# A post-norm decoder layer in one program: GpSimd's weight pieces at other places of attention, and a final chain in another order

## The chip, the cores and the metric

The kernel runs on one core of a Trainium2 chip. The metric is the device time of one execution in microseconds; the median of three runs of the kernel before is 773.63. A core has five instruction streams that run side by side and meet at semaphores: TensorE (PE; PEld is its weight load), VectorE (DVE), ScalarE (ACT), GpSimd (POOL) and SyncE (SP), which here only issues DMAs. ACT and POOL issue some DMAs too.

## What is computed

One decoder layer on 4 sequences of 512 rows with 256 columns, in float32. Three sublayers follow each other, each added to its input and normalized:

```
x = layernorm(x + attn(x))              one head, causal, B, S, D = 4, 512, 256
x = layernorm(x + xattn(x, ctx, ctx))   16 heads of 16; blocks of 128 rows attend to
                                        themselves and, in a second softmax, to a window
                                        of the neighbouring blocks; both are added
x = layernorm(x + ffn(x))               8 experts, top 2 of a gate, HID = 1024,
                                        plus one shared expert for every row

h = gelu(xf @ w1[e] + b1[e]);  out += combine[:, e] * (h @ w2[e] + b2[e])
```

## The kernel before

The program is written by hand: each engine has its own list of instructions, and the order in the list is the order of the work. Nothing is scheduled by a planner; waits are on semaphores that count.

**Attention.** A body handles one sequence b (of 4): `body(0, True, False)`, a loop over b = 1 and 2, and `body(B - 1, False, True)`. A body on TensorE has two halves of 16 units each (`half`, eight heads per half), the scores of one half beside the probabilities times values of the half before, with the other attention (`glue_and_attention1`) between them and the next projections (`project2`) behind. VectorE takes the maxima of each unit (`mx`, L1319, counted by `a_red`), and after 16 of them a chain of six tiny operations on 128x32 makes `aug` (L1333 to L1341, counted by `aug_ready`), which TensorE turns (`aug_rows`, L1767) before it goes on. GpSimd splits the raw rows into high and low halves (`split`, L540 and L543), adds value biases (`value_rows`, L629), and does parts of the norms (`norm_pow`, `norm_x2`, `keep_x1`, `keep_x2`).

**Weight pieces.** Matrix products are made of float32r halves, so each expert's second weight matrix is cut into a high and a low part ahead of time, during attention. A matrix is two pieces, 16 in all. For each, SP loads raw rows (`raw_piece`), GpSimd cuts them with an addition of zero and a subtraction on 128x1024 (`cut`, L618 and L621, counted by `cuts_set`), and SP sends both parts to a DRAM scratch (`parts_away`, counted by `cut_sent`). There are two places in SBUF, `cut_first` (place 0) and `cut_second` (place 1). The last number of `cut` and the second of `parts_away` is the turn: the same order on both engines. Where a `cut` stands in GpSimd's list, and what it waits for, decides when it runs. Before, bodies 0, 1 and 2 have three pieces each and body 3 has seven.

**Shared expert and routing.** Behind attention VectorE splits the shared weights (`shared_weights`, L1457 and L1077), ScalarE applies Gelu to 256 rows at a time (8 chunks), and the sum of input, bias and shared output is kept in `shared_y` and written to the DRAM array `row_sum` (`kept_rows`, `rows_kept`). The write of the last chunk is issued by ScalarE and counted by `last_kept`. SP's list has, behind the last pieces' sends: the biases b1T, the loads of the first experts, and the write of all rows.

**Expert tiles.** 39 tiles of 128 gathered rows. Per tile TensorE makes hidden rows, ScalarE applies Gelu, VectorE cuts them (`h_split`: `h_hi` L1614 and `h_lo`), TensorE multiplies with the second matrix (its low part, `lo_even` or `lo_odd`, is loaded for each tile), VectorE adds the bias and weighs the rows (`y_sum`: `ysum`, `yw`), and GpSimd adds them into `row_sum` by an indirect DMA (L735), each after the one before has landed. `h_hi` lies over `shared_y`, so the first `h_split` waits until that has been written out.

**The end.** The last three tiles (36 to 38) are not added in DRAM. When the sums of the others have landed, SP loads `row_sum` in eight pieces of 256 rows and GpSimd gathers three sets of rows that belong to the late tiles (`late_base`). For each late tile, TensorE adds rows of the other late tiles by products with 0/1 matrices (`late_sums`, `same`); the tile's own rows are added by VectorE (`late_own`, L1709). Then each piece and each late tile is normalized: `moments` and `bias` on VectorE, `final_pow` on GpSimd, `final_rows` on ScalarE, and is written by SP (pieces) or by GpSimd (late tiles, `late_out`, after all pieces have landed).

## Time and profile before

| what | value |
|---|---|
| median of 3 runs (lowest to highest) | 773.63 us (770.93 to 774.95) |
| profiled execution, its own time | 773.3 us |
| its span, first to last instruction | 771.5 us |
| busy: PE, DVE, ACT, POOL | 707.3, 588.6, 434.5, 315.6 us |
| mean granted TensorE clock | 0.971 of full speed |

The span is some 1.8 us shorter than the time, which also holds what lies before the first and after the last instruction. Times of rows are counted from the start of the span. On the time line attention takes the first 350 us, the shared expert and routing follow to about 480, the expert tiles to about 745, the end to 771.5. A busy share alone says little: each stage has its own limit, and the rows to read are those where one engine waits.

### The profile page before, as it was taken

How to read it: one execution, taken by the hardware profiler on the slowest of the kernel's cores; microseconds unless marked ns; L12 is line 12 of the kernel's file. 1: busy time of each engine (PE TensorE's matmuls, PEld its weight loads, DVE VectorE, ACT ScalarE, POOL GpSimd, SP SyncE). 2: the span in 40 equal slices, each digit the busy share in tenths (PEclk: the TensorE clock that was granted, in tenths of full speed). 3: DMA queues.
4: the chain of work that ended last, by engine and by line, in shares of the span. 5: the costliest groups of instructions: out<-in, count | busy, mean ns of one | idle time of the engine just before them, and what ended most of it. 6: DMA issues, size and time to landing. Idle time of an engine off the chain costs nothing.

```text
span 771.5 us, 17402 instructions
## 1 busy us (share of the span) xinstructions
PE 707.3 (92%) x5326; PEld 597.6 (77%) x5327; DVE 588.6 (76%) x1078; ACT 434.5 (56%) x1005; POOL 315.6 (41%) x228
## 2 busy tenths in 40 slices
PE   7776899999999999889999999899999999999981
PEld 5754767696759676655999998789999999999970
DVE  2759687979797976777579965678888888888875
ACT  1231365536653666356523224688888888888844
POOL 4777042517251727380030011234555444555435
PEclk9989899999999999999999999999999999999995
DMA  9133736182617267722541047996666666666673
GB/s 292 43 101 126 172 110 182 56 192 87 181 54 178 98 202 278 196 93 105 218 161 39 28 191 287 354 291 204 198 188 187 184 197 202 204 198 192 184 228 104
DMA packets 53790, 130.88 MB, mean 170 GB/s; under 512 B 6192, under 2 KB 32816, under 8 KB 46832
## 3 DMA queue, kind: packets, MB, share of 16 engines
q1 hardware_dynamic: 45264, 113.51, 45.7%
q0 software_dynamic: 7344, 10.23, 5.8%
q10 hardware_dynamic: 1136, 6.55, 2.4%
q8 instruction: 26, 0.43, 0.2%
q14 instruction: 20, 0.16, 0.1%
HBM read 95.41 MB, written 34.74 MB: 169 GB/s over the span
## 4 chain that ended last, share of the span: by engine, by line
PE 73%; DVE 13%; DMA 6%; issue 4%; POOL 2%; ACT 1%; ACTq 0%; DVEq 0%; POOLq 0%; SPq 0%
PE ps L300 34%; PE ps L1992 5%; PE ps L2222 4%; PE ps L2226 4%; PE ps L2223 4%; PE ps L2200 4%; PE ps L1966 3%; PE ps L2020 3%; PE ps L1952 2%; PE ps L2014 2%; PE ps L2041 2%; DVE mx L1319 2%; DMA row_sum<-yw,tab_f 2%; PE ps L1748 1%; DMA lo_odd<-w_parts 1%
## 5 line engine op out<-in xcount | busy, mean ns | idle before, releaser
L735 POOL DMA_INDIRECT row_sum<-yw,tab_f x36 | 82.9, 2302 | 118.2 <-DMA row_sum<-yw,tab_f 113.1
L1319 DVE TENSOR_REDUCE mx<-ps 128x4 f32<-128x512 f32 (+1 forms) x128 | 102.7, 818 | 16.9 <-PE ps L1992 15.8
L1006 ACT ACTIVATE hT<-ps,b1T 128x128 f32<-128x128 f32 x312 | 85.0, 384 | 34.0 <-PE ps L2200 34.0
L899 ACT ACTIVATE pT<-ps 128x256 f32<-128x256 f32 x128 | 49.2, 385 | 71.3 <-PE ps L2014 63.5
L2222 PE MATMUL ps<-we_r,h_hi 128*128 x312 | 80.8, 292 | 4.4 <-DVE h_hi L1614 3.9
L712 POOL DMA_INDIRECT xs<-x_rows,tab_f x39 | 41.2, 1055 | 82.3 <-DVE tab_f L1578 57.0
L1992 PE MATMUL ps<-k_stack,q_stack 96*128 96x256 f32 (+1 forms) x256 | 69.3, 352 | 5.0 <-DVE mx L1319 2.7
L1992 PEld LDWEIGHTS ps<-k_stack,q_stack 96*128 96x128 f32 x256 | 38.7, 188 | 32.1 <-issue 18.1
L2222 PEld LDWEIGHTS ps<-we_r,h_hi 128*128 128x128 f32 x312 | 58.9, 189 | 5.5 <-issue 5.5
L902 ACT ACTIVATE pT<-ps 128x256 f32<-128x256 f32 (+1 forms) x128 | 62.3, 487 | 0.1
L300 PE MATMUL ps<-home_even,xT 128*128 128x512 f32 x240 | 61.6, 406 | 0.0
L784 ACT ACTIVATE hp<-ps 128x512 f32<-128x512 f32 x78 | 48.0, 628 | 21.4 <-PE ps L300 21.4
L1077 DVE TENSOR_TENSOR home_even<-we,home_even 128x1024 fp32r<-128x1024 f32 x40 | 47.2, 1222 | 16.6 <-ACT home_even L784 16.5
L300 PE MATMUL ps<-home_odd,xT 128*128 128x512 f32 x228 | 57.7, 402 | 0.0
L1077 DVE TENSOR_TENSOR home_odd<-we,home_odd 128x1024 fp32r<-128x1024 f32 x38 | 44.8, 1222 | 15.8 <-ACT home_odd L784 15.8
L1077 DVE TENSOR_TENSOR h_lo<-hT,h_hi 128x512 fp32r<-128x512 f32 x78 | 54.1, 693 | 2.7
L300 PEld LDWEIGHTS ps<-home_even,xT 128*128 128x128 f32 x240 | 44.2, 191 | 9.5 <-DVE xT L1077 0.2
L948 ACT ACTIVATE h_full<-ps,b1T 128x256 f32<-128x256 f32 x64 | 26.4, 474 | 42.9 <-PE ps L300 42.9
L2226 PE MATMUL ps<-we_r,h_lo 128*128 x312 | 49.9, 281 | 0.0
L300 PE MATMUL ps<-xT_s,ws_s 128*128 128x256 f32 x384 | 48.2, 285 | 0.0
L300 PE MATMUL ps<-ws_s,h_s 128*128 128x256 f32 x384 | 47.8, 284 | 0.4 <-DVE h_s L1077 0.3
L300 PEld LDWEIGHTS ps<-home_odd,xT 128*128 128x128 f32 x228 | 41.4, 188 | 8.5
(288 smaller groups left out, 1731.7 us busy)
## 6 DMA issues: line engine op xcount, KB each, us to landing
lo_even<-w_parts SPq DMA_DIRECT2D x17, 1024.0 KB, 5.2
lo_odd<-w_parts SPq DMA_DIRECT2D x16, 1024.0 KB, 5.1
w_parts<-cut_first SPq DMA_DIRECT2D x10, 1024.0 KB, 6.4
we<-in_w SPq DMA_DIRECT2D x8, 1024.0 KB, 7.1
we_r<-w_parts SPq DMA_DIRECT2D x8, 1024.0 KB, 10.4
k_stack<-k_rows SPq DMA_DIRECT2D x24, 256.0 KB, 4.8
w_parts<-cut_second SPq DMA_DIRECT2D x6, 1024.0 KB, 4.1
cut_first<-in_w SPq DMA_DIRECT2D x10, 512.0 KB, 3.6
```

The lines of the kernel that those rows point to most:

```text
L300: m = nc.tensor.matmul(out, lhs(a), rhs(b), start=first and n == 0, stop=last and n == 2, skip_group_check=check)
L712: pool.indirect_dma_start(out=xs[:, q, :], out_offset=None, in_=x_rows, in_offset=bass.IndirectOffsetOnAxis(ap=rows_of_tile[:, t:t + 1], a ...
L735: pool.indirect_dma_start(out=row_sum, out_offset=bass.IndirectOffsetOnAxis(ap=rows_of_tile[:, t:t + 1], axis=0), in_=yw[:, q, :], in_offs ...
L784: nc.scalar.activation(out, in_, ACT.Copy).then_inc(s[name], 1)
L899: nc.scalar.activation(pT[:, m % 2, u % 2, 0:2 * P], ps[:, bank, 256:512], ACT.Exp, scale=SCALE2)\
L902: nc.scalar.activation(pT[:, m % 2, u % 2, 2 * P:2 * P + w], ps[:, bank + 1, 0:w], ACT.Exp, scale=SCALE2).then_inc(s["b_exp"], 1)
L1006: last = nc.scalar.activation(hT[:, c, :], ps[:, 4 + c // 4, (c % 4) * P:(c % 4 + 1) * P], ACT.Gelu, bias=b1T[:, bass.ds(e * NH + c, 1)])
L1077: nc.vector.tensor_tensor(out, full, hi.bitcast(F), ALU.subtract).then_inc(s[name], 1)
L1319: nc.vector.tensor_reduce(mx[:, i, 2 * p:2 * p + 2, r0:r0 + nb], ps[:, 2 * ((u + flip) % 2):2 * ((u + flip) % 2) + 2, 0:nb * P].rearrange( ...
L1992: m = nc.tensor.matmul(ps[:, 2 * ((u + flip) % 2) + j, 0:nb * P], q_stack[0:96, ha * HALF + PAIRS * j + p, n * P:(n + 1) * P], k_stack[0:9 ...
L2222: nc.tensor.matmul(ps[:, 6, 0:D], h_hi[:, c, :], high_rows(c), start=c == 0, stop=False)
L2226: m = nc.tensor.matmul(ps[:, 6, 0:D], h_lo[:, c, :], high_rows(c), start=False, stop=c == NH - 1)
```

## The change

It does four things.

1. GpSimd's pieces move. Body 0 has two pieces instead of three, and the piece of place 0 stands behind the context split; the loop bodies keep three; body 3 has six; two stand behind the last body, after a wait for the seventh `combine` (`cb_out`). In loop bodies the pieces wait for 7 maxima of the half instead of 8. SP's loads and sends move along, so that each turn keeps its order, and the waits on `cut_sent` get the new counts (9 and 7 for 10 and 6).
2. The last chunk's sum of input and shared output lies in `ysum` instead of `shared_y`. The first `h_split` waits for the writes of the seven other chunks alone; the wait for the last one moves to the first two `y_sum`.
3. In the final chain TensorE adds a late tile's own rows too, with `ident` in place of `same`; `late_own` goes. VectorE's list has another order: `y_sum` of the last tile after three pieces, `bias` of a piece two pieces behind its `moments`.
4. On GpSimd the third late tile's `final_pow` stands ahead of the first `late_out` instead of behind it.

```diff
@@ SP, body @@
-                parts_away(1, 3 * b, b, 1)
+                parts_away(1, 0 if first else 3 * b - 1, b, 1)
                 if last:
                     raw_piece(1, 4, 4, 1)
-                    parts_away(0, 10, 6, 0)
-                    raw_piece(0, 7, 7, 0)
-                    parts_away(1, 11, 4, 1)
+                    parts_away(0, 9, 5, 0)
+                    raw_piece(0, 6, 6, 0)
+                    parts_away(1, 10, 4, 1)
...
                 if last:
-                    parts_away(0, 12, 7, 0)
-                    raw_piece(0, 8, 6, 1)
                     raw_piece(1, 5, 5, 1)
-                    parts_away(0, 13, 6, 1)
-                    raw_piece(0, 9, 7, 1)
+                    parts_away(0, 11, 6, 0)
+                    raw_piece(0, 7, 7, 0)
+                    parts_away(1, 12, 5, 1)
+                    raw_piece(1, 6, 6, 1)
                 else:
-                    parts_away(0, 3 * b + 1, 2 * b, 0)
+                    if first:
+                        raw_piece(0, 0, 0, 0)
+                    else:
+                        parts_away(0, 3 * b, 2 * b - 1, 0)
                     sp.wait_ge(s["v_set"], b + 1)
                     sp.dma_start(c_raw[:, :, :], cT_d[:, bass.ts(nb, S)].rearrange("(k p) t -> p k t", p=P))\
...
                 aug_rows(b, 1)
                 if last:
-                    parts_away(1, 14, 5, 1)
+                    parts_away(0, 13, 7, 0)
+                    raw_piece(0, 8, 7, 1)
+                    parts_away(1, 14, 6, 1)
                     parts_away(0, 15, 7, 1)
 
-            raw_piece(0, 0, 0, 0)
             keys_away(0, 0)
@@ GpSimd, body @@
-                pool.wait_ge(s["a_red"], UNITS * 2 * b + (1 if first or last else UNITS // 2))
-                cut(1, b, 3 * b)
-                cut(0, 2 * b, 3 * b + 1)
+                pool.wait_ge(s["a_red"], UNITS * 2 * b + (1 if first or last else 7))
+                cut(1, b, 0 if first else 3 * b - 1)
+                if not first:
+                    cut(0, 2 * b - 1, 3 * b)
...
-                    cut(0, 2 * b + 1, 3 * b + 2)
+                    cut(0, 2 * b, 1 if first else 3 * b + 1)
                 else:
-                    cut(0, 8, 13)
+                    cut(1, 5, 12)
...
                 else:
-                    cut(1, 5, 14)
-                    cut(0, 9, 15)
+                    cut(0, 7, 13)
...
             body(B - 1, False, True)
+            pool.wait_ge(s["cb_out"], 2 * B - 1)
+            cut(1, 6, 14)
+            cut(0, 8, 15)
             norm_pow(2 * B - 1, 1)
@@ GpSimd, the end @@
             final_pow(PIECES, 1)
             final_pow(PIECES + 1, 1)
+            final_pow(PIECES + 2, 1)
             pool.wait_ge(s["late_step"], 3)
             pool.wait_ge(s["o_sent"], 16 * PIECES)
             late_out(0)
-            final_pow(PIECES + 2, 1)
             late_out(1)
@@ ScalarE, VectorE: the last chunk @@
-                              shared_y[:, 2 * ((CHUNKS - 1) % KEPT):2 * ((CHUNKS - 1) % KEPT) + 2, :]).then_inc(s["last_kept"], 16)
+                              ysum[:, :, :]).then_inc(s["last_kept"], 16)
...
             def kept_rows(c):
+                if c == CHUNKS - 1:
+                    return ysum[:, :, :]
...
                     if not (isinstance(t, int) and t == 0):
                         dve.wait_ge(s["y_ps"], t)
+                    else:
+                        dve.wait_ge(s["kept_out"], 16 * (CHUNKS - 1))
                     for c in range(2):
-                        if isinstance(t, int) and t == 0:
-                            dve.wait_ge(*((s["kept_out"], 16 * (CHUNKS - 1)), (s["last_kept"], 16))[c])
...
                     if free:
                         dve.wait_ge(s["y_out"], t - 1)
+                    else:
+                        dve.wait_ge(s["last_kept"], 16)
@@ VectorE, the end @@
                 moments(0, 2)
-                bias(0, 2)
                 moments(1, 2)
-                moments(2, 2)
-                bias(1, 2)
-                moments(3, 2)
-                bias(2, 2)
-                dve.wait_ge(s["base_in"], 16 * LATE)
-                late_own(0)
-                for c in range(4, PIECES):
+                for c in range(2, PIECES):
                     moments(c, 2)
-                    bias(c - 1, 2)
-                late_own(1)
-                y_sum(BULK + 2, 0, True)
-                bias(PIECES - 1, 2)
-                late_add(late_base[:, 2, :], 2, 1)
-                dve.wait_ge(s["late_sum"], LATE)
+                    bias(c - 2, 2)
+                    if c == 2:
+                        y_sum(BULK + 2, 0, True)
+                        dve.wait_ge(s["base_in"], 16 * LATE)
+                        late_add(late_base[:, 2, :], 2, 1)
+                dve.wait_ge(s["late_sum"], 1)
...
@@ TensorE, late_sums @@
-                late_sums(0, (1, 2))
+                late_sums(0, (0, 1, 2))
                 output(BULK + 2, 0)
-                late_sums(1, (2, 0))
+                late_sums(1, (2, 0, 1))
...
-                    m = nc.tensor.matmul(ps[:, LATE_BANK[i], 0:D], same[:, j, i, :], yw[:, j % 2, :],
+                    m = nc.tensor.matmul(ps[:, LATE_BANK[i], 0:D], ident[:, :] if i == j else same[:, j, i, :], yw[:, j % 2, :],
```

How the instructions stand, at three places. First GpSimd in body 0, from the value rows to the first norm of the loop (c_s is the context's split, X_home the kept rows). Before:

```order
L629 TENSOR_TENSOR v_aug<-c_raw,brow 128x64x16
L618 TENSOR_TENSOR cut_second<-cut_second,zero 128x1024
L621 TENSOR_TENSOR cut_second<-cut_second 128x1024
L618 TENSOR_TENSOR cut_first<-cut_first,zero 128x1024
L621 TENSOR_TENSOR cut_first<-cut_first 128x1024
L540 TENSOR_TENSOR c_s<-c_raw,zero 128x1024
L543 TENSOR_TENSOR c_s<-c_raw,c_s 128x1024
L618 TENSOR_TENSOR cut_first<-cut_first,zero 128x1024
L621 TENSOR_TENSOR cut_first<-cut_first 128x1024
L593 TENSOR_TENSOR rstd<-var_eps,half_pow 128x4
```

and now:

```order
L634 TENSOR_TENSOR v_aug<-c_raw,brow 128x64x16
L623 TENSOR_TENSOR cut_second<-cut_second,zero 128x1024
L626 TENSOR_TENSOR cut_second<-cut_second 128x1024
L545 TENSOR_TENSOR c_s<-c_raw,zero 128x1024
L548 TENSOR_TENSOR c_s<-c_raw,c_s 128x1024
L623 TENSOR_TENSOR cut_first<-cut_first,zero 128x1024
L626 TENSOR_TENSOR cut_first<-cut_first 128x1024
L598 TENSOR_TENSOR rstd<-var_eps,half_pow 128x4
```

One piece of cut_first has left the place ahead of the split. Second, GpSimd in the last body, from the value rows to the norm behind it (the first COPY of X_home is `keep_x2`, which waits for `aug_ready`). Before:

```order
L629 TENSOR_TENSOR v_aug<-c_raw,brow 128x64x16
L618 TENSOR_TENSOR cut_first<-cut_first,zero 128x1024
L621 TENSOR_TENSOR cut_first<-cut_first 128x1024
L593 TENSOR_TENSOR rstd<-var_eps,half_pow 128x4
L605 TENSOR_TENSOR res<-res,mv 128x1024
L608 TENSOR_TENSOR res<-res,rstd 128x1024
L618 TENSOR_TENSOR cut_second<-cut_second,zero 128x1024
L621 TENSOR_TENSOR cut_second<-cut_second 128x1024
L618 TENSOR_TENSOR cut_first<-cut_first,zero 128x1024
L621 TENSOR_TENSOR cut_first<-cut_first 128x1024
L613 COPY X_home<-res 128x1024
L593 TENSOR_TENSOR rstd<-var_eps,half_pow 128x4
```

and now, from the norm on (ahead of it stand the value rows and one piece of cut_second):

```order
L598 TENSOR_TENSOR rstd<-var_eps,half_pow 128x4
L610 TENSOR_TENSOR res<-res,mv 128x1024
L613 TENSOR_TENSOR res<-res,rstd 128x1024
L623 TENSOR_TENSOR cut_first<-cut_first,zero 128x1024
L626 TENSOR_TENSOR cut_first<-cut_first 128x1024
L618 COPY X_home<-res 128x1024
L623 TENSOR_TENSOR cut_second<-cut_second,zero 128x1024
L626 TENSOR_TENSOR cut_second<-cut_second 128x1024
L623 TENSOR_TENSOR cut_first<-cut_first,zero 128x1024
L626 TENSOR_TENSOR cut_first<-cut_first 128x1024
L598 TENSOR_TENSOR rstd<-var_eps,half_pow 128x4
```

One piece stands between the norm and the wait for `aug_ready` instead of two, and two stand behind that copy. Third, VectorE in the final chain around the last tile's `y_sum` (yw is its weighed rows, L1714 the first addition of a late tile's base, L1698 the first late tile's sum; the first row is a piece's last moments). Before:

```order
L1726 BN_AGGR mean_f<-stats_f 128x2 x2
L1731 SCALAR_TENSOR_TENSOR bias_f<-mean_f,rstd_f 128x2
L1709 TENSOR_TENSOR late_base<-late_base,yw 128x256
L1734 TENSOR_LOAD table
L1734 ISA x2
L1637 ISA
L1637 TENSOR_TENSOR ysum<-ps,b2b 128x256
L1643 TENSOR_SCALAR yw<-ysum,meta 128x256
L1731 SCALAR_TENSOR_TENSOR bias_f<-mean_f,rstd_f 128x2
L1714 TENSOR_TENSOR late_base<-ps,late_base 128x256
L1698 SCALAR_TENSOR_TENSOR fo<-ysum,meta,late_base 128x256
```

and now:

```order
L1728 BN_AGGR mean_f<-stats_f 128x2 x2
L1733 SCALAR_TENSOR_TENSOR bias_f<-mean_f,rstd_f 128x2
L1736 TENSOR_LOAD table
L1736 ISA x2
L1649 ISA
L1649 TENSOR_TENSOR ysum<-ps,b2b 128x256
L1655 TENSOR_SCALAR yw<-ysum,meta 128x256
L1716 TENSOR_TENSOR late_base<-ps,late_base 128x256
L1724 BN_STATS stats_f<-fo 128x6 x2
L1728 BN_AGGR mean_f<-stats_f 128x2 x2
```

Before, these rows stood behind the moments of all eight pieces; now they stand behind those of the first three, and five pieces follow.

## Rows read from the trace of the kernel before

**Rows 1.** The page: the chain that ended last by engine; the scatter-adds (busy, mean | idle).

```profile
PE 73%; DVE 13%; DMA 6%; issue 4%; POOL 2%; ACT 1%; ACTq 0%; DVEq 0%; POOLq 0%; SPq 0%
...
L735 POOL DMA_INDIRECT row_sum<-yw,tab_f x36 | 82.9, 2302 | 118.2 <-DMA row_sum<-yw,tab_f 113.1
```

**Rows 2.** Timeline of TensorE: start, duration, line, operation [idle before it <-what ended it].

```profile
78.71 1.01 PE L1767 MATMUL ps<-ident,aug 128*32 128x128 f32 x4 [6.86 <-DVE aug L1341]
...
148.15 0.62 PE L1992 MATMUL ps<-k_stack,q_stack 96*128 96x384 f32 x2 [0.36 <-DVE mx L1319]
...
343.63 0.72 PE L1767 MATMUL ps<-ident,aug 128*32 128x128 f32 x4 [2.95 <-DVE aug L1341]
...
489.42 0.39 PE L2222 MATMUL ps<-we_r,h_hi 128*128 x1 [2.78 <-DVE h_hi L1614]
```

**Rows 3.** Timeline of VectorE, the chain of aug in body 0 and in body 3.

```profile
72.60 1.34 DVE L1335 TENSOR_TENSOR dloc<-mx,ncross 128x32 f32<-128x32 f32 x1
73.86 1.93 DVE L1336 CAST aug<-ncross 128x32 fp32r<-128x32 f32 x1
75.83 2.40 DVE L1338 TENSOR_TENSOR aug<-ncross,aug 128x32 fp32r<-128x32 f32 x1
...
339.42 1.38 DVE L1335 TENSOR_TENSOR dloc<-mx,ncross 128x32 f32<-128x32 f32 x1
...
340.94 2.30 DVE L1338 TENSOR_TENSOR aug<-ncross,aug 128x32 fp32r<-128x32 f32 x1
```

**Rows 4.** Timeline of VectorE, the same chain in body 1.

```profile
151.19 0.21 DVE L1338 TENSOR_TENSOR aug<-ncross,aug 128x32 fp32r<-128x32 f32 x1
```

**Rows 5.** Timeline of GpSimd, pieces in body 0 and body 3.

```profile
71.55 2.34 POOL L621 TENSOR_TENSOR cut_second<-cut_second 128x1024 fp32r<-128x1024 f32 x1
73.85 1.89 POOL L618 TENSOR_TENSOR cut_first<-cut_first,zero 128x1024 fp32r<-128x1024 f32 x1
...
340.83 2.34 POOL L621 TENSOR_TENSOR cut_first<-cut_first 128x1024 fp32r<-128x1024 f32 x1
```

**Rows 6.** Windows: stretch, length, busy by engine (instructions), granted clock, DMA share, GB/s.

```profile
79.00:84.00 5.00, 4.80 (x21) 4.25 (x20) 4.50 (x9) 1.13 (x4) 0.00 (x0) 0.50 0.39 75
...
344.00:348.00 4.00, 4.00 (x31) 3.56 (x32) 0.30 (x2) 0.71 (x2) 0.68 (x1) 0.57 0.36 122
```

**Rows 7.** Timeline of ScalarE: the turned rows' copy in body 3, and the first Gelu.

```profile
340.72 1.02 ACT L784 ACTIVATE pT<-ps 128x1024 f32<-128x1024 f32 x1 [0.40 <-PE ps L1748]
...
372.50 1.28 ACT L948 ACT_TABLE_LOAD   x1 [3.57 <-PE ps L300]
```

**Rows 8.** Timeline of VectorE, shared weights and the next copy of oT.

```profile
355.83 2.29 DVE L1077 TENSOR_TENSOR ws_s<-ws,ws_s 128x2048 fp32r<-128x2048 f32 x1
...
361.73 0.69 DVE L1295 COPY oT<-ps 128x512 f32<-128x512 f32 x1 [2.28 <-PE ps L1966]
```

**Rows 9.** The page, DMA issues: engine, count, KB each, median us to landing.

```profile
w_parts<-cut_first SPq DMA_DIRECT2D x10, 1024.0 KB, 6.4
```

**Rows 10.** Timeline of VectorE, the first expert tile's h_split.

```profile
484.35 0.43 DVE L1614 CAST h_hi<-hT 128x512 fp32r<-128x512 f32 x1 [5.16 <-DMA row_sum<-shared_y]
484.81 0.69 DVE L1077 TENSOR_TENSOR h_lo<-hT,h_hi 128x512 fp32r<-128x512 f32 x1
488.85 0.43 DVE L1614 CAST h_hi<-hT 128x512 fp32r<-128x512 f32 x1 [3.35 <-DMA row_sum<-shared_y]
```

**Rows 11.** The chain that ended last, in order of time: start, us, what.

```profile
499.75 10.76 DMA lo_odd<-w_parts
```

**Rows 12.** Timeline of VectorE in the final chain: late_own and the next piece's first moments.

```profile
753.29 0.43 DVE L1709 TENSOR_TENSOR late_base<-late_base,yw 128x256 f32<-128x256 f32 x1 [0.50 <-DMA late_base<-row_sum,late_idx]
753.64 0.74 DVE L1722 BATCH_NORM_STATS2 stats_f<-fo 128x6 f32<-128x256 f32 x2
```

**Rows 13.** Timeline of GpSimd: the first and the third late write.

```profile
764.35 1.10 POOL L767 DMA_INDIRECT out<-fo,late_idx  x1 [0.82 <-issue]
...
768.00 0.98 POOL L767 DMA_INDIRECT out<-fo,late_idx  x1 [0.35 <-issue]
```

More of the change, by code:

```diff
@@ L426, in body @@
                         .then_inc(s["c_raw_in"], 16)
+                    if not first:
+                        raw_piece(0, 2 * b, 2 * b, 0)
+                    parts_away(0, 1 if first else 3 * b + 1, 2 * b, 0)
                     raw_piece(0, 2 * b + 1, 2 * b + 1, 0)
-                    parts_away(0, 3 * b + 2, 2 * b + 1, 0)
-                    raw_piece(0, 2 * b + 2, 2 * b + 2, 0)
                     sp.wait_ge(s["w1_ps"], 2 * b + 4)
@@ L461, in _ @@
             sp.wait_ge(s["pv_done"], 8 * 2 * B)
-            sp.wait_ge(cut_sent[0], 16 * 10)
-            sp.wait_ge(cut_sent[1], 16 * 6)
+            sp.wait_ge(cut_sent[0], 16 * 9)
+            sp.wait_ge(cut_sent[1], 16 * 7)
             for e in range(EARLY):
@@ L638, in body @@
                     value_rows(b, first)
-                pool.wait_ge(s["a_red"], UNITS * 2 * b + (1 if first or last else UNITS // 2))
-                cut(1, b, 3 * b)
-                cut(0, 2 * b, 3 * b + 1)
+                pool.wait_ge(s["a_red"], UNITS * 2 * b + (1 if first or last else 7))
+                cut(1, b, 0 if first else 3 * b - 1)
+                if not first:
+                    cut(0, 2 * b - 1, 3 * b)
                 if last:
-                    cut(1, 4, 11)
-                    cut(0, 7, 12)
+                    cut(1, 4, 10)
+                    cut(0, 6, 11)
                 if not first:
@@ L1432, in h_split @@
                     if not c:
-                        dve.wait_ge(cut_sent[1], 16 * 6)
+                        dve.wait_ge(cut_sent[1], 16 * 7)
                     if c:
@@ L1681, in expert_tiles @@
                 moments(0, 2)
[L1682 removed]
                 moments(1, 2)
[L1684 to L1697 removed]
+                for c in range(2, PIECES):
+                    moments(c, 2)
+                    bias(c - 2, 2)
[4 more added lines that the diff above has]
+                dve.wait_ge(s["late_sum"], 1)
                 nc.vector.scalar_tensor_tensor(out=fo[:, PIECES, 0, :], in0=ysum[:, 0, :], scalar=meta[:, BULK + 2, 1:2],
                                                in1=late_base[:, 2, :], op0=ALU.mult, op1=ALU.add).then_inc(s["late_sum"], 1)
+                bias(PIECES - 2, 2)
                 moments(PIECES, 1)
+                bias(PIECES - 1, 2)
                 for k in (1, 2):
@@ L1705, in expert_tiles @@
                 bias(PIECES + LATE - 1, 1)
-            def late_own(i):
-                dve.wait_ge(s["y_out"], BULK + i + 1)
-                nc.vector.tensor_tensor(late_base[:, i, :], late_base[:, i, :], yw[:, i % 2, :], ALU.add)\
-                    .then_inc(s["late_sum"], 1)
             def late_add(out, i, done):
@@ L1719, in moments @@
                 else:
-                    dve.wait_ge(s["late_sum"], LATE + c - PIECES + 1)
+                    dve.wait_ge(s["late_sum"], c - PIECES + 2)
                 for n in range(rows):
@@ L2263, in late_sums @@
                 for i in into:
-                    first, last = j == (1 if i == 0 else 0), j == (1 if i == 2 else 2)
-                    m = nc.tensor.matmul(ps[:, LATE_BANK[i], 0:D], same[:, j, i, :], yw[:, j % 2, :],
+                    first, last = j == 0, j == (1 if i == 2 else 2)
+                    m = nc.tensor.matmul(ps[:, LATE_BANK[i], 0:D], ident[:, :] if i == j else same[:, j, i, :], yw[:, j % 2, :],
                                          start=first, stop=last, skip_group_check=True)
```

## The prediction, made before the changed kernel ran

> **What bounds the kernel now.** I read the chain of work that ended last first [rows 1]: TensorE carries 73% of it, VectorE 13%, GpSimd 2%. So GpSimd's pieces can cost time only through somebody else, and the next view is where TensorE stands idle [rows 2]. The reader is to see four waits there. Three are in attention and end on VectorE: 6.86 us in the first body, 0.36 us in a loop body (the loop runs twice), 2.95 us in the last body. The fourth, 2.78 us, is at the first expert tile and ends on h_hi, VectorE's high half of the hidden rows.
>
> Why was VectorE late? The view is its timeline beside GpSimd's. In the first body three tiny operations on 128x32 took 1.34, 1.93 and 2.40 us [rows 3]; in a loop body the same line L1338 took 0.21 [rows 4], and I take 0.2 as the own time of all three, which have the same size. Each long one ends just as a GpSimd operation on a weight piece ends [rows 5]: dloc at 72.60 + 1.34 = 73.94 with cut_second's subtraction (71.55 + 2.34 = 73.89), the CAST at 75.79 with cut_first's addition (73.85 + 1.89 = 75.74). In the last body L1335 takes 1.38 and L1338 2.30, to 343.24, while GpSimd cuts its last piece to 343.17 [rows 3, 5]. So an operation of VectorE that works on SBUF alone stands until GpSimd's current one is over.
>
> **First body: cut(0, 0) goes behind the context split.** The piece that ran from 73.85 on is gone from there; cut(1, 0) stays and still holds dloc to 73.94. Of the chain behind it the CAST's 1.93 and the subtraction's 2.40 become about 0.2 each [rows 3, 4]: 1.73 + 2.20 = 3.9 us. TensorE's wait shrinks from 6.86 to about 3.0 us. Nobody new is late next: the projections' low halves follow the same chain, and SP's copies of augT, keys and queries start off it and move with it. The clock gives a little more. TensorE worked at half clock, 0.50, throughout 79 to 84 [rows 6], after the long wait; after a wait of 2.95 us, in the last body, the granted clock was 0.57 over four us [rows 6], a loss of 4 x 0.43 = 1.7 us of full clock against 5 x 0.5 = 2.5. I take 0.5 of the difference, since VectorE's maxima limit part of that stretch. **4.4 us**; bounds 3.4 (half a us of the chain reappears elsewhere, no clock) and 5.4 (clock as well, with the ends of the half-clock stretch outside that window). The moved piece takes the place of the piece that was behind the split before, and that one with its 4.2 us leaves for the next body, where it again takes a later piece's place. On SP raw_piece(0, 0) now stands ahead of c_raw, where a piece's send stood, with half its bytes; nothing is lost there. What hides the split's lateness is all of the second half of the body; were that cover gone, it would cost one for one.
>
> **Loop bodies: a wait for 7 maxima instead of 8.** The two pieces start one unit sooner and release the shift's tensor_scalar sooner. TensorE's 0.36 [rows 2] is the most this can give, twice: **0.7 us**; bounds 0 and 0.8.
>
> **Last body: one piece less, in another order.** cut(1, 5) now runs right after value_rows and cut(0, 7) after the norm. With one piece less, 1.89 + 2.34, GpSimd is through some 4 us sooner, ahead of the chain of aug, which then takes its own time: 1.38 + 2.30 - 0.4 = 3.3 us less, of which TensorE waited 2.95 [rows 2, 3]. Next late is ScalarE's copy of the turned rows, done at 340.72 + 1.02 [rows 7]: TensorE turns aug meanwhile and may then wait another half us, so 2.5 net. Without the long wait the half clock of 344 to 348 [rows 6], a loss of 1.7 us, should mostly go: 1.3. **3.8 us**; bounds 2.4 and 4.3.
>
> **The two last pieces, now behind combine.** Four GpSimd operations of 1.89 and 2.34 us [rows 5], 8.5 in all, start when the seventh combine is done (cb_out 7). Beside them VectorE converts the shared weights, a CAST and a subtraction, 2.29 alone [rows 8]. Each can be held to the end of one GpSimd operation, at most 2.3 each, 4.6 in all. Against that stands VectorE's idle 2.28 us before the next oT copy [rows 8]. I cost the pieces at **nothing**, hidden by that idle time; bounds 0 and 4.6 - 2.28 = 2.3 lost, if that cover is used up. The Trainium skill (SBUF — State Buffer, "SBUF: two separate sides") says that VectorE and GpSimd share a port pair under an exclusive lock, which whoever starts first keeps for its whole instruction. The ends above agree with it; by that rule a wide conversion that starts first holds GpSimd too. Queued behind these pieces on SP are two sends, b1T and the first experts' loads; VectorE's first h_split waits for the seventh send of cut_second, and ScalarE's first Gelu for b1T, at 372.50 [rows 7], 3.8 sooner now: 368.7. The way there is a send, a load and a cut, then b1T: with 6.4 for each transfer, the dearer median of a send [rows 9], 6.4 + 6.4 + 4.2 + 6.4 = 23.4 from about 343, when aug's rows are out, so 366.4. In time by 2.3.
>
> **ysum takes the last chunk's rows.** VectorE's second half of h_hi waited for the write out of shared_y, to 488.85 [rows 10]. Without that it follows the first half: 484.35 + 0.43 + 0.69 = 485.5, 3.35 us sooner; its hidden rows wait for nothing more. The wait for that write now stands before the first y_sum, behind two weight halves, when it has landed. All tiles begin up to 3.35 sooner, and TensorE's 2.78 is gone. The scatter-adds move too: of the 118.2 us idle before them 113.1 are waits for the one before [rows 1], so they are a chain of their own, which starts with the first yw. But the stage is full of weight loads: lo_odd took 10.76 us [rows 11]. I take **3.1 us**; bounds 0 (the loads set the pace) and 3.4.
>
> **The final chain.** VectorE loses late_own, 0.43 [rows 12], twice; TensorE gains one product with ident at a place where it waits for VectorE anyway. VectorE now waits for the third gather, until 753.29 [rows 12], with five pieces still to do instead of four: a piece's 0.74 and a little more, about 1 us later through ScalarE to the last send. On GpSimd the three late writes follow each other at last: their starts spread 768.00 - 764.35 = 3.65, two steps of 1.10 + 0.35 are 2.9, so 0.75 is saved [rows 13]. **0**; bounds 1.6 lost (the wait and late gathers) and 0.7 gained.
>
> Sum: 4.4 + 0.7 + 3.8 + 0 + 3.1 + 0 = 12.0. Against the profiled execution's own 773.3 that is 761.3. The median of the runs shown is 773.63, 0.3 above that execution and far inside their spread of 4.
>
> **Rivals.** (a) *The weight loads eat the expert gain:* TensorE waits for lo_odd of the fourth tile instead. For it: its 10.76. Against: its issue moves forward with the tiles. 773.3 - 8.9 = 764.4. (b) *The late pieces hold VectorE's conversions* past the oT copy, 2.3 lost: 763.6. For it speak rows 3, against it the 2.28 in rows 8. That is the port rule of the page named above (the Trainium skill) at its worst. (c) *The end gets longer,* the wait for the third gather is not made good, 1.6 lost: 762.9. (d) *GpSimd is not what stretched the small operations,* so its moves do nothing: 3.1 alone, 770.2. Against: three ends coincide within 0.1 us. (e) *Slower: b1T comes late,* since it stands on SP behind the last pieces. It decides where the three transfers of that way take 2.3 + 12.0 = 14.3 more than the 19.2 reckoned, 33.5 or about 11 each, lo_odd's time. At half as much again, 16 each, 48 in all, the Gelu and everything behind it come 48 - 21.5 = 26.5 late: 761.3 + 26.5 = 787.8. For it: that such transfers occur here; against: the sends' median of 6.4.
>
> **How the numbers follow.** Chances: forecast 0.60, (a) 0.13, (b) 0.08, (c) 0.09, (d) 0.06, (e) 0.04. About 0.5%, 3.9 us, is what a measurement of this kernel can tell from no change. Forecast, (a), (b) and (c) are faster by more: 0.90; (d) is within it: 0.06; slower 0.04. The upper bounds add up to 5.4 + 0.8 + 4.3 + 3.4 + 0.7 = 14.6, or 758.7; hence 758.5 as the range's low end. Its high end, 767.5, takes in (a), (b), (c), also (a) with (b) and a short clock; outside are (d), (e) and little more.
>
> **What would show it.** Right: L1336 and L1338 at about 0.2 in the first body and TensorE's wait there near 3 us; no wait of over half a us for aug in the last; h_hi's second half 1.1 us after the first and TensorE's 2.78 gone; four operations on pieces beside the shared weights, conversions of 2 to 4 us there, and no new wait of TensorE; the last scatter-add some 12 us sooner. Wrong: small operations still long; some us of waiting for lo_odd in the third or fourth tile; ScalarE idle for b1T; an end after the last scatter-add over 1 us longer than before.

## The result and the profile after

The changed kernel takes 760.47 us (median of 4 runs, 759.11 to 764.18), the kernel before beside it 772.79 (4 runs, 770.93 to 774.95): ratio 0.985, 95% interval 0.981 to 0.989. Two later comparisons gave 0.988 (0.983 to 0.993) and 0.984 (0.980 to 0.989). The forecast was 761.3. The profiled execution took 759.55, its span is 757.8.

The page after, the chain that ended last by engine and the scatter-adds, answers to [rows 1]:

```profile
PE 72%; DVE 11%; DMA 8%; issue 4%; ACT 3%; POOL 1%; SPq 0%; POOLq 0%; DVEq 0%; ACTq 0%
...
L743 POOL DMA_INDIRECT row_sum<-yw,tab_f x36 | 82.3, 2287 | 115.4 <-DMA row_sum<-yw,tab_f 114.1
```

TensorE still carries the chain, and the scatter-adds still wait for each other, 114.1 of 115.4 us. Next the places at which the prediction looked. TensorE, the turn of aug in body 0 and in body 3, and what follows there (answers to [rows 2]):

```profile
73.92 0.60 PE L1769 MATMUL ps<-ident,aug 128*32 128x128 f32 x4 [2.92 <-DVE aug L1349]
...
334.45 0.60 PE L1769 MATMUL ps<-ident,aug 128*32 128x128 f32 x4
335.73 1.97 PE L2043 MATMUL ps<-ident,oT 128*128 128x128 f32 x16 [0.68 <-ACT pT L792]
```

The wait of 6.86 us is 2.92, the one of 2.95 is gone, and 0.68 for ScalarE's copy is what is late next. VectorE's chain in body 0 beside [rows 3]:

```profile
71.46 0.25 DVE L1341 TENSOR_REDUCE ncross<-mx 128x32 f32<-128x96 f32 x1
71.75 1.33 DVE L1343 TENSOR_TENSOR dloc<-mx,ncross 128x32 f32<-128x32 f32 x1
73.00 0.18 DVE L1344 CAST aug<-ncross 128x32 fp32r<-128x32 f32 x1
73.22 0.21 DVE L1346 TENSOR_TENSOR aug<-ncross,aug 128x32 fp32r<-128x32 f32 x1
```

The CAST and the subtraction have their own times; dloc is still held by the piece that stayed. Windows over the same work as [rows 6], with the granted clock in the third column from the right:

```profile
74.00:79.00 5.00, 4.39 (x22) 4.08 (x22) 4.62 (x9) 1.04 (x3) 0.00 (x0) 0.66 0.96 289
335.00:339.00 4.00, 3.32 (x37) 2.75 (x37) 1.09 (x5) 1.63 (x4) 0.35 (x1) 1.00 0.33 113
```

0.66 stands where 0.50 stood, and full speed where 0.57 stood. The second holds in all three profiles of the changed kernel; in the first stretch the third of them has 0.50 again (75.90 to 80.90), so that gain does not come in every execution. GpSimd's two late pieces, and VectorE beside them (answers to [rows 8]):

```profile
341.40 1.89 POOL L623 TENSOR_TENSOR cut_second<-cut_second,zero 128x1024 fp32r<-128x1024 f32 x1 [6.04 <-DVE attn L1385]
...
348.67 4.31 POOL L626 TENSOR_TENSOR cut_first<-cut_first 128x1024 fp32r<-128x1024 f32 x1
```

```profile
344.53 2.31 DVE L1467 CAST ws_s<-ws 128x2048 fp32r<-128x2048 f32 x1
346.87 3.87 DVE L1085 TENSOR_TENSOR ws_s<-ws,ws_s 128x2048 fp32r<-128x2048 f32 x1
...
351.98 0.68 DVE L1303 COPY oT<-ps 128x512 f32<-128x512 f32 x1
```

The conversions are stretched, 3.87 against 2.29 alone, and GpSimd's last operation too, 4.31 against 2.34. The oT copy no longer waits its 2.28 us: that cover is used up. At the first expert tile, beside [rows 10]:

```profile
474.51 0.43 DVE L1624 CAST h_hi<-hT 128x512 fp32r<-128x512 f32 x1 [5.37 <-DMA row_sum<-shared_y]
...
475.58 0.42 DVE L1624 CAST h_hi<-hT 128x512 fp32r<-128x512 f32 x1
```

The second half follows the first after 1.07 us instead of 4.50. At the end, VectorE's wait for the third gather, ScalarE's rows and the late writes beside [rows 12, 13]:

```profile
740.03 0.42 DVE L1716 TENSOR_TENSOR late_base<-ps,late_base 128x256 f32<-128x256 f32 x1 [0.93 <-DMA late_base<-row_sum,late_idx]
```

```profile
741.47 8.19 ACT L1074 ACTIVATE fo<-fo,bias_f,rstd_f 128x256 f32<-128x256 f32 x16 [2.60 <-DVE bias_f L1733]
```

```profile
751.57 1.10 POOL L775 DMA_INDIRECT out<-fo,late_idx  x1 [1.70 <-ACT fo L1074]
...
754.26 0.97 POOL L775 DMA_INDIRECT out<-fo,late_idx  x1 [0.30 <-issue]
```

The first late write starts 11.5 us after the wait ends (11.1 before, 753.29 to 764.35), the third follows after 2.69 us (3.65 before).

**Where the time went, stage by stage.** One execution against one other misleads here, so both kernels were profiled again (runs before_again, after_again, after_third). The stages are differences between starts of rows: VectorE's `ncross` of each half, the end of the last aug row, the two halves of tile 0's h_hi, the first and last of the 36 scatter-adds, the landing of the third gather, the end of the span.

| stage, us | before, 2 profiles | after, 3 profiles | difference of means |
|---|---|---|---|
| start of the span to body 0's first ncross | 72.31, 70.83 | 71.46, 74.91, 73.54 | +1.73 |
| body 0, first to second ncross | 42.25, 41.39 | 37.68, 37.78, 38.41 | -3.86 |
| on to body 3's first ncross | 189.99, 189.95 | 189.02, 189.49, 189.37 | -0.68 |
| body 3, first to second ncross | 34.57, 34.64 | 34.90, 34.85, 34.85 | +0.26 |
| body 3, second ncross to the end of aug | 4.44, 4.11 | 1.19, 1.19, 1.18 | -3.09 |
| on to tile 0's first h_hi | 140.77, 140.88 | 140.26, 139.84, 140.93 | -0.48 |
| first to second half of h_hi | 4.50, 4.19 | 1.07, 1.07, 1.07 | -3.28 |
| on to the first scatter-add | 7.18, 7.17 | 7.17, 7.40, 7.17 | +0.07 |
| first to last scatter-add | 240.04, 240.57 | 241.13, 239.91, 240.07 | +0.06 |
| on to the third gather's landing | 17.19, 15.63 | 16.12, 16.79, 16.72 | +0.13 |
| on to the end of the span | 18.26, 18.97 | 17.77, 17.78, 17.77 | -0.84 |

Without the first line the differences add up to -11.71. The first line belongs to no kernel: in the fourteen profiles of this study, of all kernels, it lies anywhere from 67.95 to 74.91, and the changed kernel's second and third profile, 3.2 and 3.3 us longer than its first, start 3.4 and 2.1 later.

### The profile page after: what moved, and what is told of

The parts are those of the page before. It is cut to its first block, busy times and chain, and to the rows that moved or that the text cites. A ratio compares the mean times of both kernels' runs of the same rounds, so it can differ in the third digit from the quotient of the medians.

```text
span 757.8 us, 17412 instructions
## 1 busy us (share of the span) xinstructions
PE 701.8 (93%) x5330; PEld 593.5 (78%) x5331; DVE 581.5 (77%) x1076; ACT 433.3 (57%) x1005; POOL 319.1 (42%) x228
## 4 chain that ended last, share of the span: by engine, by line
PE 72%; DVE 11%; DMA 8%; issue 4%; ACT 3%; POOL 1%; SPq 0%; POOLq 0%; DVEq 0%; ACTq 0%
PE ps L300 32%; PE ps L1994 6%; PE ps L2224 4%; PE ps L2228 4%; PE ps L2225 4%; PE ps L2202 4%; PE ps L1968 3%; DMA row_sum<-yw,tab_f 3%; DMA we_r<-w_parts 3%; PE ps L2022 3%; PE ps L1954 2%; PE ps L2016 2%; PE ps L2043 2%; PE ps L1750 2%; DVE mx L1327 2%
## 5 line engine op out<-in xcount | busy, mean ns | idle before, releaser
L743 POOL DMA_INDIRECT row_sum<-yw,tab_f x36 | 82.3, 2287 | 115.4 <-DMA row_sum<-yw,tab_f 114.1
```

The source lines that it names most:

```text
L743: pool.indirect_dma_start(out=row_sum, out_offset=bass.IndirectOffsetOnAxis(ap=rows_of_tile[:, t:t + 1], axis=0), in_=yw[:, q, :], in_offs ...
```

## The experiments

Stages by the same rows; the ratio is the time to the kernel before in the same comparison, with its 95% interval.

| run | ratio | body 0 | body 3, ncross to ncross | body 3, aug | h_hi | scatter-adds | gather to end |
|---|---|---|---|---|---|---|---|
| pieces_only | 0.9895 (0.986 to 0.993) | 37.19 | 35.10 | 1.18 | 3.81 | 238.92 | 18.62 |
| ysum_only | 0.996 (0.992 to 1.000) | 42.13 | 35.18 | 4.43 | 1.07 | 240.73 | 18.25 |
| chain_only | 0.997 (0.994 to 1.000) | 42.30 | 34.31 | 5.49 | 4.43 | 237.90 | 21.81 |
| loads_late | 0.984 (0.979 to 0.989) | 38.36 | 36.06 | 1.19 | 1.07 | 241.50 | 17.78 |
| short_before | 0.984 (0.978 to 0.989) | 37.81 | 33.26 | 1.19 | 1.86 | 239.34 | 18.83 |
| short_after | 0.977 (0.972 to 0.983) | 36.61 | 33.26 | 1.19 | 1.07 | 240.62 | 17.77 |
| gated | 1.000 (0.996 to 1.004) | 48.34 | 35.67 | 1.17 | 1.07 | 240.73 | 17.79 |
| loads_one | 0.983 (0.978 to 0.987) | 38.30 | 35.24 | 1.19 | 1.07 | 239.11 | 17.78 |
| gate4_one | 0.981 (0.978 to 0.983) | 37.80 | 33.53 | 1.19 | 1.07 | 235.99 | 21.84 |

**One part alone.** The attention part (number 1 of the change):

```diff
-                cut(1, b, 3 * b)
-                cut(0, 2 * b, 3 * b + 1)
+                cut(1, b, 0 if first else 3 * b - 1)
+                if not first:
+                    cut(0, 2 * b - 1, 3 * b)
...
+            pool.wait_ge(s["cb_out"], 2 * B - 1)
+            cut(1, 6, 14)
+            cut(0, 8, 15)
```

> The kernel before with the attention part of the change alone (piece turns on SP and GpSimd, the counts 9 and 7, 7 for UNITS // 2). Theory, by the shifts between the two traces: 0.85 at the start, 4.58 in body 0, 0.93 in the loop bodies, 0.29 lost at the head of body 3, 3.98 in its rest, so 10.05 below the kernel before (profiled execution near 763.2, ratio 0.987); VectorE still waits 2.2 to 2.3 for the kept rows between the halves of tile 0's h_hi, and the first scatter-add stands as far behind that as before, so nothing more is lost or won in the experts. Rival 1, the 0.85 at the start is chance of one execution: 9.2 below (764.1). Rival 2, GpSimd's pieces were not what slowed the augmented rows: 0 to 3 below (770 or more).

Body 0 and aug of body 3 are as short as in the changed kernel, and h_hi's halves still stand 3.8 apart, on the kept rows. 0.9895 of 772.58 is 8.1 us less, nearer the 9.2 without the start's gain than the 10.05. The last chunk's rows alone (number 2):

```diff
-                              shared_y[:, 2 * ((CHUNKS - 1) % KEPT):2 * ((CHUNKS - 1) % KEPT) + 2, :]).then_inc(s["last_kept"], 16)
+                              ysum[:, :, :]).then_inc(s["last_kept"], 16)
```

> The kernel before with the last chunk's rows sent from ysum and with h_split's wait for them moved to y_sum, and nothing else. Theory: the 2.78 us wait of TensorE ahead of the second half of tile 0's output goes, the first yw comes 3.2 to 3.4 us sooner, the first two scatter-adds land later than before (near 10 us each where 9.1 and 8.3 stood), since the weights of experts 6 and 7 start no sooner, and about 2.2 of the 3.4 reach the last scatter-add: 771.1 (ratio 0.997). Forecast's own term: 3.1, so 770.2. Rival: the scatter-adds give all of it to the weight loads, 773.3 within 0.5.

h_hi's halves follow each other at once. The ratio's 3 us agrees with 2.2 and with 3.1; its interval nearly touches no gain, so it decides nothing between them. The final chain alone (numbers 3 and 4):

```diff
-                late_sums(0, (1, 2))
+                late_sums(0, (0, 1, 2))
...
-                late_own(0)
```

> The kernel before with the final chain's part alone (all three late sums on TensorE with the identity, no late_own, VectorE's and GpSimd's new order of the pieces). Theory from the trace after: last scatter-add's start to the end of the span goes from 35.4 to near 34.3 (the two transfers that were quicker by 1.05 in that execution are chance or follow from the other parts; the order itself gives 0.4), so 772.9 to 772.2. If the order gives it all: 33.9, 771.8. Forecast's term: 0 (1.6 lost to 0.7 gained), 773.3. Rival (c), the wait for the third gather is the end: 1.6 lost, 774.9. In all cases nothing ahead of the last scatter-add moves.

Rival (c) of the prediction falls: the time is not longer. The 21.81 is no price of the order. In this execution the third gather landed 252.0 us after the first scatter-add (257.2 in the first profile of before), and the chain that ended last comes down VectorE's own list, its `h_split` and its moments of the pieces (start, length, what):

```profile
743.73 0.69 DVE h_lo L1077
744.42 0.67 DVE stats_f L1712 x2
```

Of these 5.2 us 21.81 - 17.78 = 4.0 were given back behind the gather. The list of tiles thus ends little more than 1 us ahead of the scatter-adds, and sooner scatter-adds alone are worth no more than that.

**Is it GpSimd?** The work of each piece is cut to a sixteenth, in the kernel before and in the changed one (the subtraction likewise; the transfers stay):

```diff
-                nc.gpsimd.tensor_tensor(cuts[place][:, 0, :], cuts[place][:, 1, :].bitcast(F),
-                                        zero[:, :, 0].broadcast_to([P, CUT]), ALU.add)
+                nc.gpsimd.tensor_tensor(cuts[place][:, 0, 0:64], cuts[place][:, 1, 0:64].bitcast(F),
+                                        zero[:, :, 0].broadcast_to([P, 64]), ALU.add)
```

> The kernel before with GpSimd's work on the weight pieces all but taken out: each of the two operations of a piece works on 64 of its 1,024 columns, and both halves of the part written out are the raw piece (so the experts' second weights are wrong; transfers and counts are as before). Theory, GpSimd's piece operations hold VectorE's small operations: VectorE's chain from ncross to the last aug write takes 1.2 to 2.3 in body 0 (6.25 before) and 1.2 in body 3 (4.44), body 0 (first ncross to the next) 37 to 38 (42.26), and 8 to 10 are gone before the experts: near 763.5, about what the attention part of the change gives. Rival, something else of these stretches (transfers, TensorE's clock) slows the chain: it stays above 4 in both and the time stays within 3 of before.

> The changed kernel with the same cut of GpSimd's work. Theory, the pieces at their new places cost nothing any more: VectorE's ws_s operations, stretched to 2.31 and 3.87 beside the late pieces, fall to 1.2 and 2.3, but from the last body's chain to the first h_hi takes 140.3 within 0.6, as in the changed kernel, and each loop body and body 0 take the same within 0.6; the time is within 2 of the changed kernel. Rival (b), the late pieces hold VectorE on the path: that stretch is 1 to 2.3 shorter. A second rival, the pieces still cost in the loop bodies: first ncross of body 1 to that of body 3 more than 0.6 shorter.

It is. With the old order and short pieces VectorE's chain in body 0 runs at its own pace, from the timeline of VectorE:

```profile
70.94 0.19 DVE L1335 TENSOR_TENSOR dloc<-mx,ncross 128x32 f32<-128x32 f32 x1
71.05 0.19 DVE L1336 CAST aug<-ncross 128x32 fp32r<-128x32 f32 x1
71.27 0.21 DVE L1338 TENSOR_TENSOR aug<-ncross,aug 128x32 fp32r<-128x32 f32 x1
```

and the time is that of the changed kernel, though from other terms: parts 2 to 4 are not in it, while the first stretch of body 3 is 1.3 us and the gap between h_hi's halves 2.5 us shorter than before. Rival (d) falls. In the changed kernel the short pieces make ws_s 1.22 and 2.29 again, and the way from aug to the first h_hi is 141.00 us, no shorter than 139.84 to 140.93. A nearer row tells it more sharply. The oT copy starts 17.73 us behind the end of aug in the changed kernel and 17.44 with short pieces, the one after it 23.92 in both, and ScalarE's first Gelu 28.21 in both: the late pieces cost nothing, rival (b) falls. But body 0 and the first stretch of body 3 lose another 1.3 and 1.6 us. In body 0 it is dloc, 1.33 against 0.19. In body 3 the changed kernel's own timeline tells, VectorE and GpSimd:

```profile
298.16 0.25 DVE L1341 TENSOR_REDUCE ncross<-mx 128x32 f32<-128x96 f32 x1
298.45 0.56 DVE L1343 TENSOR_TENSOR dloc<-mx,ncross 128x32 f32<-128x32 f32 x1
...
302.90 0.19 DVE L1376 TENSOR_TENSOR cw<-cw,ps 128x32 f32<-128x32 f32 x1
303.13 0.35 DVE L1377 RECIPROCAL cw<-cw 128x32 f32<-128x32 f32 x1
303.51 1.49 DVE L1378 TENSOR_TENSOR cw<-wloc,cw 128x32 f32<-128x32 f32 x1
```

```profile
296.58 2.38 POOL L626 TENSOR_TENSOR cut_second<-cut_second 128x1024 fp32r<-128x1024 f32 x1
300.58 1.89 POOL L623 TENSOR_TENSOR cut_first<-cut_first,zero 128x1024 fp32r<-128x1024 f32 x1 [1.62 <-DMA cut_first<-in_w]
302.55 2.40 POOL L626 TENSOR_TENSOR cut_first<-cut_first 128x1024 fp32r<-128x1024 f32 x1
```

The third piece holds dloc (0.56 against 0.20), the fourth cw<-wloc,cw (1.49 against 0.19): 0.36 + 1.30 = 1.66, the 1.6 of the table. The second of these holds stood in the kernel before too, from its timeline of VectorE:

```profile
304.85 0.20 DVE L1335 TENSOR_TENSOR dloc<-mx,ncross 128x32 f32<-128x32 f32 x1
...
309.56 1.48 DVE L1370 TENSOR_TENSOR cw<-wloc,cw 128x32 f32<-128x32 f32 x1
```

There dloc was free (0.20, and 0.40 in before_again; 0.56, 0.48 and 0.55 in the changed kernel), and this makes most of the 0.26 that the changed kernel loses in that stretch. What is not held is as telling: RECIPROCAL and TENSOR_REDUCE, also on SBUF alone, and cw<-cw,ps, with one operand in PSUM, run at their own pace beside the same GpSimd operations.

**The two kernels again.** No edit.

> The kernel before once more, for a second profiled execution. Theory, the place of body 0's first ncross (72.31, and 71.5, 71.4, 70.0, 68.5, 68.0 in the others so far) is chance of an execution, from the first loads, and belongs to no kernel: anywhere from 67 to 73 again. Body 0 takes 42.3 and the chain of body 3 4.4 to 5.5 again, since those are no chance; first to last scatter-add 238 to 240, third gather to end 18.2 to 18.6. Rival, the changed kernel starts sooner by its own doing: 72 to 73 here, and all kernels with the old first load alike; that stands against the 68.0 of the final chain alone already.

> The changed kernel once more, timed beside the others. Theory: body 0 37.2 to 38.4, chain of body 3 1.2, first h_hi to second 1.07, first to last scatter-add 241 within 1 (1 to 3 longer than in kernels that start it later), third gather to end 17.8; median 760 to 762, ratio 0.985. Rival, the 1.08 that first to last scatter-add lost against before was chance: 238 to 240 here.

> The changed kernel on the same chip as the two beside it: 760 to 763.5, body 0 37.2 to 38.4, body 3 ncross to ncross 34.8 to 36.1, first to last scatter-add 240 to 241.5, third gather to end 17.8.

before_again starts at 70.83; the start is chance. The rival of after_again holds: first to last scatter-add is 239.91 and 240.07, so the loss of 1.08 read from the first pair of traces was chance as well. Over all profiles those with the last chunk in ysum lie a little higher (240.7 on average in seven, without the two that load in a row) than those without (239.4 in five), with overlapping ranges; whether a loss of 1 us is in it stays open.

**The weight loads beside the first scatter-adds.** Two ways to move the 4 MB of experts 6 and 7, both in the changed kernel:

```diff
+            sp.wait_ge(s["y_ps"], 4)
             load_expert(6)
             load_expert(7)
```

> The changed kernel with one more wait on SP ahead of the loads of experts 6 and 7: until the output of tile 3 is summed (about 25 us later; with this routing these experts come up long after that). Theory, that these 4 MB cost the first scatter-adds 2.9 us and only part was won back: the first two scatter-adds land in 6 to 8 us where 10.6 and 9.8 stood, TensorE's waits of 0.54 and 0.78 near 503.8 and VectorE's 2.03 at 503.56 go, and if the loads cost less beside later tiles the end comes 1 to 2.5 sooner (757 to 758.5). Rival 1, a scatter-add that runs beside these loads pays the same wherever they stand, since one follows on the other: first ones quicker, later ones slower by as much, end within 0.5 of the changed kernel. Rival 2, the first landings are long for another reason (the lo_even loads of ScalarE's queue, the xs gathers): first two still 9 to 10.5.

```diff
-            load_expert(6)
-            load_expert(7)
+            load_first(6)
+            sp.wait_ge(s["we_in"], 32 * 6 + 16)
+            load_second(6)
+            sp.wait_ge(s["we_in"], 32 * 7)
+            load_first(7)
+            sp.wait_ge(s["we_in"], 32 * 7 + 16)
+            load_second(7)
```

> The changed kernel with the four transfers of experts 6 and 7 one after the other, each issued when the one ahead of it has landed. Theory, their 4 MB cost the scatter-adds about the same wherever they lie beside them: first landings 7 to 10, first to last scatter-add 240 to 241.5, no gain. Rival, it is the crowd of four at once that costs: first to last scatter-add 238 to 239.5, about that of the kernels with the kept rows in their old place, and up to 1.5 less in all.

Late, the first scatter-adds land in 3.88 and 3.76 us (10.57 and 9.83 in the changed kernel), but first to last takes 241.50: rival 1, they pay wherever the loads lie. (As written, that kernel would also wait for ever where the routing gives the first tiles to experts 6 and 7.) One after the other, each load lands sooner, from the DMA issues of 480 to 510, changed kernel first:

```profile
we<-in_w SPq DMA_DIRECT2D x2, 1024.0 KB, 11.6
we_r<-w_parts SPq DMA_DIRECT2D x2, 1024.0 KB, 15.1
```

```profile
we<-in_w SPq DMA_DIRECT2D x2, 1024.0 KB, 7.8
we_r<-w_parts SPq DMA_DIRECT2D x2, 1024.0 KB, 7.5
```

and the fourth scatter-add starts 22.9 us after the first (506.00 - 483.10) instead of 25.7 (508.41 - 482.76). 0.983 beside 0.984 in the same comparison settles no gain in time.

**Pieces held back.** First two of them, body 0's and body 3's fourth:

```diff
-                pool.wait_ge(s["a_red"], UNITS * 2 * b + (1 if first or last else 7))
+                if first:
+                    pool.wait_ge(s["s1_max"], 4 * NT)
+                else:
+                    pool.wait_ge(s["a_red"], UNITS * 2 * b + (1 if last else 7))
...
                     cut(1, 4, 10)
+                    pool.wait_ge(s["cb_out"], 2 * B - 2)
                     cut(0, 6, 11)
```

> The changed kernel with two pieces held back until VectorE's short operations on two SBUF operands are past: body 0's cut_second piece waits for the last nmax (near 82 us) in place of the first mx, and is sent away behind the load of c_raw; body 3's fourth piece waits for the end of the combine (near 307). Theory, GpSimd holds those VectorE operations and no others here: body 0's chain falls from 2.31 to 1.17 and body 0 from 37.2 to 38.4 to about 36.6; in body 3 the 1.49 of cw<-wloc,cw falls to 0.19 and first to second ncross from 34.9 to about 33.6; the rest as in the changed kernel: 2.4 less, ratio to before lower by 0.003. Rival, the held pieces are late for what follows (c_s, v_aug, the weight loads) or meet other VectorE operations: one of the two stretches not shorter, or the way to the first h_hi longer by over 1.

A miss: dloc took 0.19 in body 0 and aug was through in 1.16 us, and then ScalarE stood 10.86 us for the piece's send, from its timeline:

```profile
91.78 1.08 ACT L799 ACTIVATE v_s<-ps 128x512 fp32r<-128x512 f32 x2 [10.86 <-DMA w_parts<-cut_second]
```

ScalarE's list waits at L843 of the changed kernel for that send before it writes v_s and the turned probabilities pT_s; cut_second lies over pT_s in memory, and the theory had left that out. In body 3 the held piece left cw<-wloc,cw at 0.19, but the third piece ran later in this execution and held dloc for 1.32. Then body 3's fourth piece alone, with the loads in a row:

```diff
                     cut(1, 4, 10)
+                    pool.wait_ge(s["cb_out"], 2 * B - 2)
                     cut(0, 6, 11)
```

> The changed kernel with two small edits together: body 3's fourth piece waits for the end of the combine (as it did in the run that held two pieces back), and the four transfers of experts 6 and 7 go one after the other. Theory: the fourth piece no longer meets cw<-wloc,cw (0.19 in place of 1.49), so first to second ncross of body 3 is 33.5 to 34.6 (34.85 to 36.06 in the changed kernel, and as long as that again where the third piece meets dloc); body 0 is 37.2 to 38.4 as in the changed kernel, since its piece stands where it did; first to last scatter-add 239 to 240; 757 to 759.5, a ratio near 0.982. Rival 1, the piece's delay shows in v_aug and the stretch stays at 34.9 or more with VectorE's cw at 0.19. Rival 2, the 239.11 of the loads in a row was chance: 240 to 241.5.

```profile
302.68 0.19 DVE L1384 TENSOR_TENSOR cw<-wloc,cw 128x32 f32<-128x32 f32 x1
```

cw is at its own time and the stretch at 33.53, 1.3 below the changed kernel. 757.0 us (754.79 to 761.49) is the lowest median of a complete kernel here. Against the kernel before it is faster (0.981); against the changed kernel the intervals overlap, so only the 1.3 in body 3 is shown. Its 235.99 of scatter-adds, 3.1 less than in the run of the loads alone, is not the loads' doing, since those are the same in both, and 21.84 behind the gather gives 4.1 back, as in the run of the final chain alone.

## Why the prediction held, and where it did not

**First body, 4.4: 3.9.** The mechanism is shown by short_before. The chain gave 3.77 (6.25 and 5.95, now 2.33 in the mean). The half a us for the clock is the step that failed: the shorter wait of TensorE brings it in some executions only. In the five us behind the turn of aug the granted clock was 0.50 to 0.53 in the four profiles with the old order and full pieces. In the changed kernel's three it was 0.66, 0.66 and 0.50 with the same short chain, and the rest of body 0 took 35.37, 35.44 and 36.07 us, beside 36.00 and 35.45 in the two profiles of the kernel before: 0.1 less in the mean. What decides whether the clock rises sooner stays open. dloc stayed at 1.33, as reckoned.

**The rule behind it was too wide.** The prediction's step "an operation of VectorE that works on SBUF alone stands until GpSimd's current one is over" fails for RECIPROCAL, TENSOR_REDUCE and BATCH_NORM_STATS2, which ran at 0.35, 0.25 and 0.42 beside pieces. Held were CASTs from SBUF (aug, ws_s), TENSOR_TENSORs with both operands in SBUF (dloc, aug, cw, ws_s) and TENSOR_SCALARs on SBUF (var_eps, shift). The Trainium skill (SBUF — State Buffer, "SBUF: two separate sides") has it narrower in just this way: the lock is for VectorE's operations in a mode that takes both ports or with two SBUF inputs; by that rule, the trace agrees. The prediction took from it only who holds the lock. The 1.3 us of cw in body 3 stood in the trace of before and fell under the wider rule as well; the prediction overlooked it.

**Loop bodies, 0.7: 0.7, in part by luck.** TensorE's wait for mx of [rows 2], 0.36 us and 0.34 in the loop's second pass, is gone in every kernel with the new pieces, and `shift`, a TENSOR_SCALAR, is held for 1.06 us instead of 1.98. But a later one, `var_eps`, 0.17 alone, now stands longer beside a GpSimd operation (1.44 to 1.88 us, 0.97 and 1.05 before), and TensorE waits behind it. From after_again, VectorE, GpSimd and TensorE:

```profile
176.14 1.88 DVE L1155 TENSOR_SCALAR var_eps<-mv 128x4 f32<-128x4 f32 x1
```

```profile
176.10 1.89 POOL L623 TENSOR_TENSOR cut_first<-cut_first,zero 128x1024 fp32r<-128x1024 f32 x1
```

```profile
178.94 0.50 PE L1994 MATMUL ps<-k_stack,q_stack 96*128 96x256 f32 x2 [0.56 <-DVE mx L1327]
```

This wait, which the prediction did not foresee, is 0.12, 0.56 and 0.34 us in the three profiles of the changed kernel, 0.81 in pieces_only and 1.05 in gate4_one, where the stage takes 189.94 and 190.17 us, as long as before. Over all eight profiles with the new pieces at full length the stage is 189.62 in the mean, over the four with the old ones 190.02: 0.4, with overlapping ranges.

**Last body, 3.8: 3.3,** as 3.09 in the chain, 0.48 on the way behind it and 0.26 lost ahead of it. ScalarE's copy is late next by 0.68, as foreseen (half a us). The half clock went altogether: the 16 products with oT, 1.97 us now, were before

```profile
344.30 3.44 PE L2041 MATMUL ps<-ident,oT 128*128 128x128 f32 x16
```

and of these 1.5 us the later start for ScalarE's copy takes back some 0.7.

**Late pieces, 0: 0,** by the first Gelu and the way to h_hi with and without their work.

**ysum, 3.1: 3.0.** 3.28 at h_hi, 0.07 + 0.06 + 0.13 lost behind it. Rival (a) did not come as told, no tile waited for lo_odd; the loads slow the first scatter-adds instead, and in the mean of the profiles that costs nothing that can be told from chance.

**Final chain, 0: 0.84 gained,** above its bound of 0.7 (0.8 if all five profiles with the old order are taken); this is the term that was mis-sized. In the first pair of traces the extra piece behind the third gather costs 0.48 (11.54 against 11.06 from the end of that wait to the first late write) instead of the 1 us of that step, since ScalarE's 16 rows, 8.19 us in a row, set the pace and not VectorE's pieces (the chain that ended last runs through 7.02 us of them); and the late writes save 3.65 - 2.69 = 0.96 instead of 0.75. That makes 0.48 of the 0.84; the rest is the longer end of before_again, 18.97. Rival (e) did not come: ScalarE's first Gelu waits 3.58 us at 362.47 for TensorE, and not for b1T.

In all 11.7 of the 12.0, two terms half a us high and one 0.84 low: that they nearly cancel is luck, and so is part of the loop bodies' 0.7.

## What to carry to other kernels

Beside a long GpSimd operation only some of VectorE's operations were held here: look in the trace for CASTs, for TENSOR_SCALARs and for TENSOR_TENSORs with two SBUF operands that end with GpSimd's row, and put GpSimd's work beside reductions and operations with a PSUM operand. Before a buffer's work is moved later, look up who waits for its memory. And take stages between fixed rows from two or three profiles of each kernel before a microsecond between two traces is explained.

## What the runs showed that was not expected

The time to body 0's first ncross varied by 7 us (67.95 to 74.91) between executions of nearly the same program. The clock behind the same short wait of TensorE was 0.66 in two executions of the changed kernel and 0.50 in a third. GpSimd's operation is stretched by VectorE as well, which the prediction named but did not size: a subtraction of 2.34 us took 4.31 and ended 2.24 us after the conversion beside it. Four loads of 1 MB issued together landed after 11.6 and 15.1 us, one after the other after 7.8 and 7.5 each.
